# Graph attention: the 4-byte weighing of a unit in one block of sixteen matmuls or in two of eight

**Profile.** The page is one execution under the profiler, slowest core; times in us unless marked ns, Lnnn a source line. Parts: engine busy times, 40 slices in busy tenths (PEclk is TensorE's granted clock), DMA queues, the critical chain, the costliest instruction groups (busy, mean ns, idle before and its releaser), DMA issues.

```text
span 2177.5 us, 38559 instructions
## 1 busy us (share of the span) xinstructions
PE 1932.9 (89%) x9575; PEld 961.6 (44%) x9582; DVE 1514.3 (70%) x2686; ACT 1551.0 (71%) x2406; POOL 1377.8 (63%) x817
## 2 busy tenths in 40 slices
PE   4977666379999999999999999999999999999994
PEld 3443222144454454454444445445445444444442
DVE  3538998767776676776677677667767767766676
ACT  3204444278887887887888788888878878887883
POOL 0025998246766766776676676666766766676673
PEclk9978998689999999999999999999999999999997
DMA  7100000044544544554454454444444454454543
GB/s 194 39 0 0 0 0 1 10 78 82 105 83 78 103 90 77 96 97 77 92 101 77 85 106 79 92 92 86 92 85 93 87 99 84 82 100 78 90 90 65
DMA packets 635425, 166.91 MB, mean 77 GB/s; under 512 B 631920, under 2 KB 633200, under 8 KB 635376
## 3 DMA queue, kind: packets, MB, share of 16 engines
q1 hardware_dynamic: 628672, 160.90, 39.6%
q10 hardware_dynamic: 6704, 5.40, 0.9%
HBM read 13.13 MB, written 2.10 MB: 7 GB/s over the span
## 4 chain that ended last, share of the span: by engine, by line
PE 71%; DVE 9%; issue 8%; POOL 4%; ACT 3%; SPq 2%; DMA 1%; DVEq 1%; ACTq 0%; POOLq 0%
PE ps L826 16%; PE ps L839 12%; PE ps L855 11%; PE ps L859 11%; PE ps L873 6%; PE ps L866 3%; PE ps L891 3%; PE ps L639 2%; POOL adjT L1552 2%; DVE pt L1377 2%; PE ps L880 2%; POOL tmp_d L1548 2%; DVE onorm L1388 2%; ACT probs L447 2%; PE ps L881 1%
## 5 line engine op out<-in xcount | busy, mean ns | idle before, releaser
L1365 DVE CUSTOM_DVE_ANT_0 masked<-ps,adj_mask,cur_scale 128x1024 f32<-128x1024 f32 x576 | 739.0, 1283 | 437.8 <-PE ps L826 299.4
L1597 POOL TENSOR_TENSOR d_lo<-probs,d_hi 128x1024 f16<-128x1024 f32 x288 | 614.5, 2134 | 228.7 <-ACT d_hi L456 208.2
L1589 POOL TENSOR_SCALAR zm<-zc 128x512 f32<-128x512 f32 x144 | 276.3, 1919 | 325.3 <-issue 265.4
L826 PE MATMUL ps<-ax,y_hi 128*128 (+1 forms) x1152 | 344.5, 381 | 1.7 <-ACT ax L545 1.1
L826 PE MATMUL ps<-ax,y_lo 128*128 (+1 forms) x1152 | 344.0, 380 | 0.0
L447 ACT ACTIVATE probs<-masked,neg_max 128x1024 f32<-128x1024 f32 x288 | 330.2, 1147 | 4.8
L447 ACT ACTIVATE probs<-masked,shift 128x1024 f32<-128x1024 f32 x288 | 327.4, 1137 | 0.8 <-DVE shift L1369 0.5
L839 PE MATMUL ps<-ident,probs 128*128 128x128 f32 x2304 | 302.6, 274 | 28.1 <-DVE pt L1377 26.2
L456 ACT ACTIVATE d_hi<-probs 128x1024 f16<-128x1024 f32 x288 | 304.2, 1056 | 19.9
L839 PEld LDWEIGHTS ps<-ident,probs 128*128 128x128 f32 x2304 | 264.0, 141 | 105.4 <-DVE pt L1377 55.5
L859 PE MATMUL ps<-pt,xs 128*64 128x512 f32 x1152 | 278.4, 602 | 5.5
(11 more groups left out here) (253 smaller groups left out, 2418.8 us busy)
## 6 DMA issues: line engine op xcount, KB each, us to landing
pt_hi<-d_hi SPq DMA_TRANSPOSE x288, 3.2
pt_lo<-d_lo SPq DMA_TRANSPOSE x288, 3.3
adjT<-in_adjT ACTq DMA_DIRECT2D x8, 512.0 KB, 10.5
tmp_d<-in_adj SPq DMA_DIRECT2D x8, 512.0 KB, 3.5
x_nat<-in_x SPq DMA_DIRECT2D x8, 256.0 KB, 7.4
out<-x SPq DMA_DIRECT2D x4, 512.0 KB, 4.5
w_all<-in_WhT ACTq DMA_DIRECT2D x2, 256.0 KB, 6.0
w_out<-in_W_out ACTq DMA_DIRECT2D x2, 256.0 KB, 7.2
```

The costliest lines, as they stand in the source:

```text
L826: last = nc.tensor.matmul(ps[:, 2 * (t % 2) + c, :], at(y, v % 2, slice(t * P, t * P + P)), at(ax, batch_of(v, out_unit), slice(c * HALF, ...
L1365: nc.vector.tensor_tensor_reduce(out=masked[:, t % 2, :], in0=ps[:, 2 * (t % 2):2 * (t % 2) + 2, :].rearrange("p a b -> p (a b)"), in1=adj ...
L1589: g.tensor_scalar(zm[:, cc, :], zc[:, cc, :], 0.0, -0.99, ALU.min, ALU.mult).then_inc(s("zm"), 1)
L1597: g.tensor_tensor(d_lo[:, t, :], probs[:, t, :], d_hi[:, t, :], ALU.subtract).then_inc(s("d_lo"), 1)
```

**Timings so far.**

- median of 3 runs: 2178.94 us (2178.77 to 2184.11)
- the profiled execution: 2179.38 us, span 2177.5 us
- PE (TensorE matmul) busy: 1932.9 us, 89%
- DVE (VectorE) busy: 1514.3 us, 70%
- ACT (ScalarE) busy: 1551.0 us, 71%
- POOL (GpSimd) busy: 1377.8 us, 63%
- L859, the 4-byte weighing: 1152 matmuls, 278.4 us
- from 700 to 1900 us: PE busy 290.55, 291.57, 290.75 and 291.39 us in the four stretches of 300 us; granted clock 1.00

**Computes.**

```python
def gat_layer(x, graph, W, b):                 # b: 8 batches, n, m: 1024 nodes, d: 128 per head
    h = x @ W
    s = jnp.einsum('bnd,bmd->bnm', h, h) * graph
    s = jnp.where(s == 0.0, NEG_INF, s)
    a = jax.nn.softmax(s, axis=2)
    return jnp.einsum('bnm,bmd->bnd', a, h) + b

heads = jax.vmap(lambda W, b: gat_layer(flow_x, graph, W, b))(Wh, bh)     # 8 heads
cat = jnp.moveaxis(heads, 0, 2).reshape(B, N, H * D)
x = jax.nn.leaky_relu(cat, negative_slope=0.01)
out = gat_layer(x, graph, W_out, b_out)
...
x = _layernorm(x + _L0_gnn_ref(...), axis=-1)     # first part, about 350 us, not touched
x = _layernorm(x + _L1_gnn_ref(...), axis=-1)     # the two attention layers above
```

**Patch.** In `unit` on TensorE, at row tile 1 all four parts of the previous unit's cc = 1 weighing are issued (sixteen matmuls), and nothing at row tile 3. Before, two parts (eight matmuls) stood at row tile 1 and two at row tile 3. Nothing else is changed: no buffer, no wait, no other engine's code.

```diff
@@ -907,7 +907,7 @@
                     if t >= 6:
                         weigh(v, 0, t - 6, o)
                     elif t < 4 and not first:
-                        for cc, part in (((0, 2), (0, 3)), ((1, 0), (1, 1)), (), ((1, 2), (1, 3)))[t]:
+                        for cc, part in (((0, 2), (0, 3)), ((1, 0), (1, 1), (1, 2), (1, 3)), (), ())[t]:
                             weigh(v - 1, cc, part, prev_out)
```

**Estimate beforehand.** TensorE, busy about 97% between 700 and 1,900 us, was taken to bound the kernel by its own sequence. 63 units at 0.50 us give 31 us, at 0.3 us 19; 22 was taken: 2157 us, range 2144 to 2171.

**Outcome.** Run time stayed within half a per cent, up by 0.50%.

The changed kernel took 2192.07 us in the median of six runs (2189.29 to 2196.72), the kernel before 2180.93 us in six (2178.77 to 2184.11). The ratio is 1.0050, 95% interval 1.0035 to 1.0066: 11 us more, where 22 us less was forecast. The profiled execution after has a span of 2194.8 us; TensorE is busy 1926.9 us in it, 6.0 us less than before, and the sixteen-matmul line L859 263.1 us, 15.3 us less. The granted clock is 0.91 from 400 to 700 us and 1.00 from 700 us to the end of the attention layers, in both. So TensorE does less and the kernel takes longer: it waits more.

What follows compares the result with a forecast made beforehand.

Steps and rivals of the forecast that it cites:

- In eight units the output projection's matmuls stand beside, and I count nothing.: In eight units, matmuls of the same form stand beside the moved block, so a gain of zero was counted there.
- One border costs 0.15 + 0.18 + 0.17 = 0.50 us.: Around the second block on TensorE, one border goes per unit; 63 x 0.50 = 31 us was the ceiling.
- One term of the three: Eight of these matmuls take 1.87 us after another kind, 1.72 us after their own form: 0.15 us a border.
- The second term: Behind the second block stand 0.18 us of issue, counted as part of the border's cost.
- the third term: make_y's first matmul takes 0.39 us behind the block instead of 0.22 us behind transposes: 0.17 us.
- The dead heat: At make_y, TensorE is free at 1204.51, zc ends at 1204.49; if TensorE waits, 0.3 us a unit, 19 us.
- The wait for VectorE's pt copy: TensorE's wait, 26.2 us over 68 times, should move along and neither grow nor vanish.
- The rival by which the maskings of tiles 4 to 6 come later and hold up the exponential: Maskings 1.7 us later delay exp and pt copy; net 0.3 us lost a unit, 2198 us; slower by over 0.3%: 0.05.
- 0.85 for faster: For the whole kernel, the chance given to a gain of over 0.3%.

**Why the prediction was wrong.**

**The main cause.** The kernel became slower, 2180.93 to 2192.07 us (ratio 1.0050, 1.0035 to 1.0066), because of the eight units in which the output projection's h is made too. There the second block of eight matmuls had stood between h's last matmul and the turn of tile 4, which writes the same PSUM bank, and its 1.72 us covered the time in which ScalarE and VectorE read h out. With the block moved to row tile 1, TensorE waits 1.35 us for VectorE's read in each, 10.8 us over 8 times; this wait did not exist before. Less what a later wait gives back, each such unit is 1.26 us longer. With the move made in those eight units alone the kernel took 2190.94 us, ratio 1.0044 (1.0028 to 1.0061); with it made in all units but those it took 2185.61 us, ratio 1.0015 (1.0006 to 1.0025).

**"In eight units the output projection's matmuls stand beside, and I count nothing."** This is the step behind most of the loss. The prediction asked what border was saved in those units, found none, and put zero. It did not ask what the moved 1.72 us had been covering. The order of TensorE's work around the next use of bank 4 was in the code, and the profile before showed no wait there: none, because the block filled the time almost exactly. In that unit of the profile before, VectorE ended its second read at 1235.15 us and TensorE's turn began at 1235.51. After the change, where the turn does wait, it begins 0.23 us after that read, so the block had left 0.13 us to spare.

**"One border costs 0.15 + 0.18 + 0.17 = 0.50 us."** A border is a place where TensorE goes from these matmuls to others, and this sum, times 63 units, was the whole forecast gain. One term of the three was right: a block of sixteen takes 3.65 us, two of eight 1.94 + 1.87 = 3.81, a saving of 0.16 us. The Trainium skill, "TensorEngine Tiling (Array Packing)", section "Key Properties", states that changing the tiling mode drains TensorE; these blocks write 64 partitions each and their neighbours 128, and the saving of 0.16 us agrees with it in kind. No run here tells a drain from another cost of the change of shape. The second term, 0.18 us of issue behind the block, was no cost of the border but came from ScalarE's read of PSUM bank 7 into zc and TensorE's register instructions behind it. With that read halved, and the blocks where they were, the 0.18 us vanished from the chain and the kernel took 2171.67 us, ratio 0.9956 (0.9942 to 0.9970). Of the third term, y's first matmul at 0.39 instead of 0.22 us, nothing came back: it takes 0.32 us right behind the block and 0.38 or 0.39 us after a wait.

**The dead heat: y could start at 1204.51 us, the read into zc ends at 1204.49.** This was to decide between a gain of 0.50 and one of 0.3 us a unit (0.50 less 0.17 is 0.33). The two times were reckoned well: in a unit of the changed kernel TensorE is free at 1312.90 and the read ends at 1312.95. The comparison was wrong, since y does not start when the read ends. From the read's end to y's first matmul it is 0.35 us in the kernel before, 0.34 us in the changed one, and 0.34 to 0.35 us with one block and shorter reads. In the very rows that the prediction read, the read ends at 1204.49 and y starts at 1204.83. So y was held by the read before the change, and a unit could gain nothing from TensorE's coming earlier. The time goes mostly to TensorE's own queue: its first register instruction starts 0.04 us after the read's end, a second follows, both on the line that picks the next head's weights, and the matmul starts 0.30 us after the first began. The Trainium skill, "Perfetto Trace Analysis", section "Summary: the profiler window per engine type", states that the propagation of a semaphore lies outside the window shown for ScalarE; of the 0.34 us in this case's rows only the first 0.04 us can be that.

**Why an ordinary unit even lost a little.** Before, the read started when ScalarE was through with the row tile before it. After, project (the matmul that fills bank 7) comes 1.7 us later and the read starts 0.22 us after project's end. The chain is now project, 0.22 us, read 0.70, 0.33 us, y, where it was project, scores 0.86, the second block 1.87, 0.18 us. From the first of the sixteen matmuls to y it is 7.58 us, 7.51 us before. 63 units times 0.07 us is 4.4 us; with the eight others left as they were, 0.15% was measured, 3 us.

**Was the saving real and only hidden?** Mostly not. With the read cut to 16 of 512 columns, one block in the ordinary units gave 2167.81 us, ratio 0.9944 (0.9927 to 0.9960), and two blocks with the same cut 2170.76 us, ratio 0.9953 (0.9937 to 0.9970); a unit took 22.41 and 22.43 us. I had forecast 17 us between them. The round trip from project through ScalarE to y is 0.86 us at the least even then (0.23 us to the read, 0.27 us of it, 0.35 us to y), as long as the scores beside it. The block of sixteen saves 0.16 us, y's matmul, 0.38 us after a wait against 0.32 us, gives 0.06 back, and 0.08 more goes at row tile 6, where TensorE now catches up with the last DMA turn: its matmul starts 0.12 us after the landing in 49 of 54 such units, against about 0.4 us in most units of the kernel before. That last wait is read from the traces and was not tested by itself.

**What was right.** The wait for VectorE's pt copy moved along, 26.2 us before and 22.9 us after, the rest being covered in the eight units. The rival by which the maskings of tiles 4 to 6 come later and hold up the exponential did not come true: TensorE's turn waits for the exponential once, 1.9 us, before and after. What did slow the kernel stood in no rival of the forecast. The forecast of 2157 us, range 2144 to 2171, and its 0.85 for faster rested on a gain in every unit, and there is none.

**What to carry to other kernels.**

Before work is moved away from a place, look for what its time covers there: which bank or buffer the next instructions reuse, and who is still reading it. A profile shows no wait where filler work fills one exactly, so this is read from the code with the time of the reads beside it, above all in the rare variants of a loop body: here a wait of 1.35 us in 8 of 72 units made most of the loss. And a short gap in front of a matmul that the profile calls issue may be the tail of a wait: take the end of each thing the matmul depends on, look for register instructions in the queue between the wait and the matmul, and only then call the gap a cost of the border.

**What the runs showed of the hardware that I had not expected.**

From the end of ScalarE's read of PSUM to y's first matmul it is 0.34 to 0.35 us where y waits, whatever the read's length: 512, 256 or 16 columns (0.69, 0.47 and 0.27 us). The release itself is a small part of it. TensorE's queue starts its next instruction 0.04 us after the read's end, with 512 columns and with 16. The rest is two register instructions of 0.145 and 0.046 us, the gaps around them, and the start of the weight load. From VectorE to TensorE the chain has both cases: 0.04 us from normalise to project, with no register instruction between, and 0.22 us from the read of bank 4 to the turn, with two. Whether y would start sooner with the register instructions ahead of the wait was not tried.

The read itself hardly scales: a thirty-second of the columns takes 39% of the time.
